# Query, key and value projected transposed for two tiles at once, with the rotary step done in place in PSUM

### What does this kernel compute?

```python
h = einsum('bct,bcd->bdt', x, weights[condition])      # 32x32 mix inside each sequence
q = h @ Wq.T    # 32 heads of 16
k = h @ Wk.T    # 8 heads of 16, shared by 4 query heads each
v = h @ Wv.T
q = q * cos + rotate_half(q) * sin                     # the same for k
scores = q @ k.T / 4 + causal mask
x1 = x + softmax(scores) @ v @ Wo.T
# then a gated expert layer and a merged feed-forward layer
out = x1 + ffn(cond2(x1))
```

### Which lines change?

Both tiles of a pair lie side by side in `hT`, and the projection has the weights as its stationary operand and the 256 tokens of the pair as the moving one. Six outputs of 128 rows (k, v and four parts of q) come out with the head dimension on the partitions, the first halves of all heads in the upper 64 partitions and the second halves in the lower 64 (the host permutes the rows of the weights for that). The rotary step is four VectorE instructions for k and four for each half of q; it reads and writes the bank in PSUM. So q and k need no transposes, and v is copied to SBUF and transposed with two identity products. The transposed probabilities of the odd units go to `b_s`, so that two units' transposes stand together, and the values of two units after them. The orders of work on all engines are rewritten, the output projection of pair k moves into the body of pair k, and the prologue has all four main products of the fused weight. Three of the four low parts of `w2b2` go from GpSimd to VectorE; the condition weights of the second tile are loaded through GpSimd's queue. The diff, cut to its core:

```diff
@@ -139,28 +136,28 @@
         b_pt, b_o = b_po[:, 0:512], b_po[:, 512:1024]
         b_out = [b_out0, b_out1]
 
-        def projected(n, t):
-            return b_po if (n, t) == (0, 1) else b_qkv
+        b_q = [b_qkv[:, 0:512], b_qkv[:, 512:1024]]
+
+        def rope_bank(j):
+            return (b_q[0][:, 0:2 * P], b_q[1], b_q[0])[j]
 
...
+        def probs_bank(u):
+            return b_pt if u % 2 == 0 else b_s
 
...
-            def rope_sum(n, t):
-                pool.wait_ge(sm["rope_terms"], 3 * (2 * n + t) + 3)
-                nc.gpsimd.tensor_tensor(qk[:, :, :], rope_cos[:, :, :], rope_sin[:, :, :],
-                                        ALU.add).then_inc(sm["roped"], 1)
-
...
+            def value_high(n):
+                act.wait_ge(sm["kv_done"], n + 1)
+                nc.scalar.copy(vT[:, :], b_q[0][:, 2 * P:4 * P]).then_inc(sm["v_copied"], 1)
+
+            def value_copy(n):
+                act.wait_ge(sm["vT"], n + 1)
                 if n > 0:
-                    act.wait_ge(v_scr[t], 16 * n)
-                nc.scalar.copy(vst[:, t, :], projected(n, t)[:, D + P:D + 2 * P]).then_inc(sm["v_out"], 1)
-
...
+            def k_high(n):
+                act.wait_ge(sm["roped"], 3 * n + 1)
+                nc.scalar.copy(kT_hi[:, :, :].rearrange("p t n -> p (t n)"), rope_bank(0)).then_inc(sm["kT_h"], 1)
+
+            def q_high(n, j):
+                act.wait_ge(sm["roped"], 3 * n + j + 1)
+                if n > 0 and j == 1:
+                    act.wait_ge(sm["scored"], unit(n - 1, UNITS - 1) + 1)
+                nc.scalar.copy(QT_hi[:, :, 2 * (j - 1):2 * j, :],
+                               rope_bank(j).rearrange("p (r b s) -> p b r s", r=2, s=S)).then_inc(sm["qT_h"], 1)
+
...
             def mix_low(n, t):
                 dve.wait_ge(sm["hT_h"], 2 * n + t + 1)
-                low(hT_lo[:, t].rearrange("p c n -> p (c n)"), b_mix[:, :],
-                    hT_hi[:, t].rearrange("p c n -> p (c n)"), sm["hT_l"])
-
-            heads = (D + P) // HD
-            half = HD // 2
-
-            def rope_cosines(n, t):
-                dve.wait_ge(sm["q_done"], 2 * n + t + 1)
-                dve.wait_ge(sm["v_out"], 2 * n + t + 1)
-                if n > 0 or t > 0:
-                    dve.wait_ge(sm["roped"], 2 * n + t)
-                q = projected(n, t)[:, 0:D + P].rearrange("p (h d) -> p h d", d=HD)
-                c_out = rope_cos[:, :, :].rearrange("p c (h d) -> p (c h) d", d=HD)
-                nc.vector.tensor_tensor(c_out, q, cos.unsqueeze(1).broadcast_to([P, heads, HD]),
+                low(hT_lo[:, :, t], b_mix[:, :].rearrange("p (c n) -> p c n", c=C), hT_hi[:, :, t], sm["hT_l"])
+
+            def rope(n, j):
+                if j == 0:
+                    dve.wait_ge(sm["kv_done"], n + 1)
+                    dve.wait_ge(sm["v_copied"], n + 1)
+                else:
+                    dve.wait_ge(sm["q_done"], 2 * n + j)
+                if (n, j) == (0, 0):
+                    dve.wait_ge(sm["const_in"], 16)
+                elif n > 0 or j > 0:
+                    dve.wait_ge(sm["roped"], 3 * n + j)
+                runs = 8 if j == 0 else 16
+                terms = 3 * (3 * n + j)
+
+                def spread(a):
+                    return a[:, 0:S * runs].rearrange("p (b s) -> p b s", s=S)
+
+                src = spread(rope_bank(j))
+                low_rows, high_rows = slice(0, P // 2), slice(P // 2, P)
+                for to, of in ((low_rows, high_rows), (high_rows, low_rows)):
+                    nc.vector.tensor_tensor(spread(rope_sin)[to], src[of],
+                                            sin[to].unsqueeze(1).broadcast_to([P // 2, runs, S]),
+                                            ALU.mult).then_inc(sm["rope_terms"], 1)
+                dve.wait_ge(sm["rope_terms"], terms + 2)
+                nc.vector.tensor_tensor(src, src, cos.unsqueeze(1).broadcast_to([P, runs, S]),
                                         ALU.mult).then_inc(sm["rope_terms"], 1)
-
-            def rope_sines(n, t):
-                q = projected(n, t)[:, 0:D + P].rearrange("p (h d) -> p h d", d=HD)
-                s_out = rope_sin[:, :, :].rearrange("p c (h d) -> p (c h) d", d=HD)
-                for lo, hi in ((0, half), (half, 0)):
-                    nc.vector.tensor_tensor(s_out[:, :, lo:lo + half], q[:, :, hi:hi + half],
-                                            sin[:, lo:lo + half].unsqueeze(1).broadcast_to([P, heads, half]),
-                                            ALU.mult).then_inc(sm["rope_terms"], 1)
-
-            def rope_add(n, t):
-                dve.wait_ge(sm["rope_terms"], 3 * (2 * n + t) + 3)
-                if n > 0 or t > 0:
-                    dve.wait_ge(sm["qT"], 2 * n + t)
-                nc.vector.tensor_tensor(qk[:, :, :], rope_cos[:, :, :], rope_sin[:, :, :],
-                                        ALU.add).then_inc(sm["roped"], 1)
-
...
+            def k_low(n):
+                dve.wait_ge(sm["kT_h"], n + 1)
+                low(kT_lo[:, :, :], rope_bank(0).rearrange("p (t n) -> p t n", t=2), kT_hi[:, :, :], sm["kT_l"])
+
...
 
-            def project_q(n, t, part):
-                if part == 0:
-                    pe.wait_ge(sm["hT_l"], 2 * n + t + 1)
-                    if n > 0:
-                        pe.wait_ge(sm["qT_l"], 2 * n + t)
-                last = split_product(projected(n, t)[:, 0:D],
-                                     [(hT_hi[:, t, c], hT_lo[:, t, c], wqkv_hi[:, c, 0:D], wqkv_lo[:, c, 0:D])
-                                      for c in (2 * part, 2 * part + 1)], part == 0, part == 1)
-                if part == 1:
-                    last.then_inc(sm["q_done"], 1)
-
-            def project_kv(n, t):
-                if n > 0:
-                    pe.wait_ge(sm["kT_l"], 2 * n + t)
-                else:
-                    pe.wait_ge(sm["hT_l"], t + 1)
+            def project(n, dst, at):
                 for c in range(C):
-                    if (n, t) == (0, 0):
+                    if n == 0 and at == D:
                         pe.wait_ge(sm["wqkv_l"], c + 1)
-                    last = split_product(projected(n, t)[:, D:QKV],
-                                         [(hT_hi[:, t, c], hT_lo[:, t, c], wqkv_hi[:, c, D:QKV], wqkv_lo[:, c, D:QKV])],
-                                         c == 0, c == C - 1)
-                last.then_inc(sm["kv_done"], 1)
-
-            def transpose_qk(n, t):
-                pe.wait_ge(sm["roped"], 2 * n + t + 1)
-                if (n, t) == (0, 0):
+                    cols = slice(at, at + P)
+                    last = split_product(dst, [(wqkv_hi[:, c, cols], wqkv_lo[:, c, cols],
+                                                hT_hi[:, c].rearrange("p t n -> p (t n)"),
+                                                hT_lo[:, c].rearrange("p t n -> p (t n)"))], c == 0, c == C - 1)
+                return last
+
+            def project_kv(n):
+                pe.wait_ge(sm["hT_l"], 2 * n + 2)
+                if n > 1:
+                    pe.wait_ge(sm["x1_sum"], 2 * (n - 2) + 1)
+                elif n == 1:
+                    pe.wait_ge(sm["qT_l"], 2)
+                project(n, b_q[0][:, 0:2 * P], D)
+                project(n, b_q[0][:, 2 * P:4 * P], D + P).then_inc(sm["kv_done"], 1)
+
+            def project_q(n, j):
+                if j == 2:
+                    pe.wait_ge(sm["kT_l"], n + 1)
+                elif n > 1:
+                    pe.wait_ge(sm["x1_sum"], 2 * (n - 2) + 2)
+                for half in range(2):
+                    last = project(n, rope_bank(j)[:, 2 * P * half:2 * P * half + 2 * P], P * (2 * (j - 1) + half))
+                last.then_inc(sm["q_done"], 1)
+
+            def transpose_v(n):
+                pe.wait_ge(sm["v_copied"], n + 1)
+                if n == 0:
                     pe.wait_ge(sm["const_in"], 16)
-                if (n, t) == (0, 1):
-                    pe.wait_ge(sm["qT_l"], 1)
-                    pe.wait_ge(sm["kT_l"], 1)
-                nc.tensor.transpose(b_qkv[:, D:D + P], qk[:, REP, :], ident).then_inc(sm["kT"], 1)
-                for r in range(REP):
-                    last = nc.tensor.transpose(b_qkv[:, P * r:P * r + P], qk[:, r, :], ident)
-                last.then_inc(sm["qT"], 1)
+                else:
+                    pe.wait_ge(sm["oT_l"], 2 * (n - 1) + 1)
+                for t in range(2):
+                    last = nc.tensor.transpose(b_o[:, P * t:P * t + P], vT[:, P * t:P * t + P], ident)
+                last.then_inc(sm["vT"], 1)
...
             def scores(k, u):
                 t = u // 2
                 if u % 2 == 0:
                     pe.wait_ge(sm["kbd_l"], 2 * (2 * k + t + 1))
-                    pe.wait_ge(sm["kbd_h"], 2 * k + t + 1)
-                    pe.wait_ge(sm["qT_l"], 2 * k + t + 1)
-                if unit(k, u) > 0:
+                    if t == 0:
+                        pe.wait_ge(sm["kbd_h"], 2 * k + 2)
```

(254 more changed lines are left out.)

459 lines of the change are left out of this document (185 added, 274 removed).

### What did one profiled run look like?

How to read it: one execution, slowest core, us unless ns; L and a number is a source line. 1 busy time by engine, 2 the same in 40 slices (tenths; PEclk the granted TensorE clock), 3 DMA queues, 4 the chain that set the end, 5 groups by cost and what they waited for, 6 DMA issues and landing times.

```text
span 306.1 us, 6113 instructions
## 1 busy us (share of the span) xinstructions
PE 296.4 (97%) x2146; PEld 268.0 (88%) x2146; DVE 197.8 (65%) x496; ACT 141.9 (46%) x359; POOL 151.6 (50%) x138
## 2 busy tenths in 40 slices
PE   6999999899999999999999999999999998999995
PEld 6677888789998999999898989899898997898995
DVE  1696765866566855866486755875486755675463
ACT  1465666554536372554436362636335352725120
POOL 1046667586625563466535572466545663552100
PEclk9999999999999999999999999999999999999999
DMA  7962420402032300411041301321040101303001
GB/s 238 409 246 29 164 55 2 115 13 51 3 90 70 86 4 10 149 49 44 0 120 41 85 3 44 114 52 41 2 120 36 19 0 46 85 0 105 36 34 69
DMA packets 33711, 22.02 MB, mean 72 GB/s; under 512 B 21650, under 2 KB 27922, under 8 KB 33298
## 3 DMA queue, kind: packets, MB, share of 16 engines
q1 hardware_dynamic: 32146, 16.11, 19.2%
q10 hardware_dynamic: 1536, 5.53, 4.7%
HBM read 16.39 MB, written 5.24 MB: 71 GB/s over the span
## 4 chain that ended last, share of the span: by engine, by line
PE 90%; DVE 4%; DMA 2%; ACT 1%; POOL 1%; issue 1%; DVEq 0%; ACTq 0%
PE b_out L973 31%; PE b_qkv L973 25%; PE b_s L973 8%; PE b_po L1065 5%; PE b_po L1049 5%; PE b_mix L983 4%; PE b_out L1135 2%; PE b_qkv L1020 2%; DMA afbf_sb<-afbf_dram 2%; PE b_out L1146 2%; PE b_out L1133 1%; PE b_po L973 1%; PE b_out L1125 1%; DVE rope_sin L639 1%; ACT Kbd_hi L447 1%
## 5 line engine op out<-in xcount | busy, mean ns | idle before, releaser
L297 POOL TENSOR_TENSOR wqkv_raw<-wqkv_raw,rowmax 128x512 f32<-128x512 f32 x32 | 33.6, 1051 | 56.1 <-DVE rowmax L667 56.1
L973 PE MATMUL b_out<-fw_hi,wfull_hi 128*128 128x324 f32 x208 | 49.7, 312 | 0.0
L302 POOL TENSOR_TENSOR wqkv_raw<-wqkv_raw,rowinv 128x512 f32<-128x512 f32 x32 | 33.6, 1050 | 24.6 <-DVE rowinv L675 24.6
L973 PE MATMUL b_qkv<-wqkv_hi,hT_hi 128*128 128x256 f32 (+1 forms) x120 | 40.8, 340 | 0.0
L973 PE MATMUL b_qkv<-wqkv_lo,hT_hi 128*128 128x256 f32 (+1 forms) x120 | 40.7, 339 | 0.0
L973 PE MATMUL b_qkv<-wqkv_hi,hT_lo 128*128 128x256 f32 (+1 forms) x120 | 40.6, 339 | 0.0
L447 ACT ACTIVATE Kbd_hi<-kT_hi,const 128x128 fp32r<-128x128 f32 x128 | 39.3, 395 | 0.0
L461 ACT ACTIVATE wqkv_raw<-wqkv_raw 128x512 f32<-128x512 f32 x32 | 20.2, 632 | 36.7 <-POOL wqkv_raw L297 36.7
L973 PEld LDWEIGHTS b_out<-fw_hi,wfull_hi 128*128 128x128 f32 x208 | 35.8, 188 | 0.7 <-issue 0.2
L314 POOL TENSOR_TENSOR Kbd_lo<-kT_lo,const 128x512 fp32r<-128x512 f32 x32 | 32.6, 1041 | 0.0
L973 PE MATMUL b_out<-fw_lo,wfull_hi 128*128 128x324 f32 x104 | 32.2, 310 | 0.0
(11 more groups left out here) (193 smaller groups left out, 752.3 us busy)
## 6 DMA issues: line engine op xcount, KB each, us to landing
xt<-x_dram SPq DMA_DIRECT2D x16, 256.0 KB, 3.0
wfull<-xT_dram SPq DMA_DIRECT2D x8, 512.0 KB, 3.5
out_dram<-afbf_sb SPq DMA_DIRECT2D x16, 256.0 KB, 2.1
wqkv_raw<-wqkv_dram ACTq DMA_DIRECT2D x4, 384.0 KB, 6.0
w2b_raw<-w2b_dram ACTq DMA_DIRECT2D x1, 1280.0 KB, 10.0
afbf_sb<-afbf_dram ACTq DMA_DIRECT2D x1, 1024.0 KB, 5.7
wfull<-wf_dram ACTq DMA_DIRECT2D x1, 1024.0 KB, 6.8
v_scratch<-vst SPq DMA_DIRECT2D x16, 64.0 KB
```

What stands on the lines that cost most here:

```text
L297: nc.gpsimd.tensor_tensor(att[:, u % 2], att[:, u % 2], m, ALU.subtract).then_inc(sm["shifted"], 1)
L302: nc.gpsimd.tensor_tensor(att[:, u % 2], att[:, u % 2], r, ALU.mult).then_inc(sm["normed"], 1)
L973: last = nc.tensor.matmul(dst, a, b, start=(first and c == 0 and n == 0), stop=(final and c == len(chunks) - 1 and n == 2))
```

### How long did it take before?

| what | value |
|---|---|
| median of 3 runs | 308.08 us (307.97 to 308.57) |
| the profiled execution's own time | 308.17 us |
| span of its profile | 306.1 us |
| TensorE (PE) busy | 296.4 us, 97% of the span, 2146 products |
| weight loads (PEld) busy | 268.0 us, 88% |
| VectorE (DVE) busy | 197.8 us, 65% |
| ScalarE (ACT) busy | 141.9 us, 46% |
| GpSimd (POOL) busy | 151.6 us, 50% |
| from 115 to 150 us | PE 35.00 of 35 us, DVE 23.67, ACT 16.41, POOL 19.17 |
| from 0 to 60 us | PE 55.80 of 60 us |
| from 255 us to the end | PE 45.62 of 51 us |
| one identity transpose (L1020) by itself | 0.27 us |
| granted TensorE clock | 1.00 of full speed |

### Did it help?

Slower: a run takes 5.5% more time than it did.

The changed kernel takes 325.1 us (324.31 to 325.77, 4 runs) where the kernel before takes 308.13 us (4 runs beside it): a ratio of 1.0547, 95% interval 1.0521 to 1.0573. It is slower by 17 us. The profiled execution has a span of 322.6 us, 16.5 us more than before.

The account below looks back on a forecast made before the run. The prediction took TensorE to bound the kernel and summed 308.1 us - 7 (transposes) - 2 (fewer block changes) + 2 (waits and prologue) = 301 us, with a range of 296 to 308 us.

Parts of the forecast that it names:

- The projections cost the same on TensorE: TensorE, per pair: 24 products each of 512 and 256 columns, 8.6 us, become 72 of 256, again 8.6 us.
- Eight transposes less and fewer changes between kinds of work save about 9 us of TensorE: TensorE: ten transposes a pair become two, 7.0 us less over eight pairs; fewer score/value block changes save about 2 us.
- The rotary step takes 7.2 us of VectorE in a pair, 29 us more over the kernel: VectorE: 7.2 us a pair where its multiplies took 3.6 us, 29 us more over the kernel, some 75% busy.
- TensorE's waits for it cost 1 us in all, and the prologue another 1 us: 1 us for q's second half waiting for k's low part; 1 us for VectorE's added prologue work before first scores.
- The strongest way to the other side: TensorE waits for rotary chain and masks 1.5 us a pair, 12 in all; prologue loses 2 us: 313 us; slower: 0.11.

### Why was the prediction wrong?

The main cause of the measured outcome, 325.1 us instead of 308.1 us, is the rotary step on VectorE. It has four dependent instructions for each of its three pieces, 7.3 us in each of the eight pairs of tiles, and it makes VectorE's queue the chain that TensorE waits for, in the prologue, in body 0 and in every steady pair. With the sine multiplies and the sum left out and all else of the change in place, the kernel takes 298.6 us instead of 325.1 us; with the sum alone left out it takes 310.8 us.

In what follows the period is the time from the first mask of the scores of one pair to that of the next.

- *The projections cost the same on TensorE.* Right: products of 256 columns start 0.12 us apart, as forecast.
- *Eight transposes less and fewer changes between kinds of work save about 9 us of TensorE.* Right in sum. With the sines and the sum left out the new order took 298.6 us against 308.1 us, 9.5 us less; TensorE was busy for 286.8 us against 296.4 us, and the period was 32.56 us against 33.70 us. How the saving divides between the transposes and the changes between kinds of work wasn't measured.
- *The rotary step takes 7.2 us of VectorE in a pair, 29 us more over the kernel.* Right on the step itself: 7.3 us. But VectorE's busy time rose by 41.0 us. In a steady pair 1.4 us of the rise are two kinds of tiny instructions that now last until a GpSimd instruction ends, and the prediction had no term for them.
- *TensorE's waits for it cost 1 us in all, and the prologue another 1 us.* Wrong, and this is the step that failed. They cost 26.5 us. Of the 25.6 us between the two spans (322.6 and 297.0 us), 13.3 us had gathered when the scores of pair 2 were first masked (102.16 against 88.86 us). Another 12.4 us came in the five periods from there to pair 7: four of 34.85 instead of 32.56 us, and the last of 34.84 instead of 31.66 us.
- *The strongest way to the other side was waits of 1.5 us in a pair and 2 us of the prologue, 313 us.* The mechanism was the right one, and both sizes were too small: TensorE's gaps are 2.0 us in 35 in the steady stretch, and the prologue and the first two bodies lost over 13 us.

The prediction failed in how it priced a wait. It had VectorE at some 75% (measured 74%) and looked at one wait only, that of the second half of q for the low part of k. It put all waits of this kind at 1 us in the whole kernel; this one alone was 0.73 us in every steady pair. But from the first rotary multiply of k to the gated hidden state VectorE has 13.3 us of work in one queue without a break, and the largest steady wait (1.12 us) came at the end of it, in front of a small transpose that stands ahead of the values in TensorE's queue. In a body with less TensorE work to cover it the same queue cost more: 3.1 us in the prologue, where three low parts of the merged output weights that GpSimd had made before also stood in it, and 4.0 us in body 0.

Three rivals remain to be weighed.

- *The new order of work.* It isn't at fault by itself, since with the three instructions left out it took 298.6 us, less than the kernel before. The kernel before, with four more VectorE multiplies for every tile in its own order, took 341.8 us, more than the changed kernel, though its VectorE was busy for less time in a period (26.9 against 28.1 us). So neither order bears such work at that place. Whether another order of VectorE's queue would hide the rotary step better wasn't tried.
- *VectorE blocked by GpSimd.* It is blocked in every steady pair (a multiply-add of 8 elements took 0.82 us instead of 0.21 us). But with this one and the comparison before it left out the kernel still took 321.8 us, and its period fell only by 0.46 us, which is about the work that was left out of the tile where nothing was blocked. The Trainium skill's page "SBUF — State Buffer", section "Who interferes with whom", says that VectorE shares a pair of ports with GpSimd as an exclusive lock, and that a VectorE instruction with two inputs in SBUF contends with a GpSimd instruction that reads SBUF. By that rule, the trace agrees: the multiply-add, which has two inputs in SBUF, ended at 181.69 us, about where the first of the two GpSimd products that began at 180.64 us ended (2.03 us for both).
- *The clock.* After the wait of 4.0 us the granted clock was 0.58 of full speed over 4 us, a mix of the two levels 1.2 and 2.4 GHz. With identity products put into the two long waits it stayed at 1.00 there and the kernel took 322.9 us, 2.2 us less, though TensorE did no useful work more. So it is a small part of the loss, and it came with the waits. The Trainium skill's page "TensorE: Matmul & The Clock Gate", section "What's actually happening", has the clock follow how busy TensorE has been; the trace agrees, with 1.00 in the 4 us of the wait and 0.58 in the 4 us behind it.

The 13.3 us ahead of pair 2 are thus accounted for in the main: TensorE's waits of 3.1, 4.0, 1.5 and 1.1 us, none of which is there with the sines and the sum left out, make 9.7 us, and the clock some 2.7 us. What the three low parts of the merged weights add to the wait of the prologue isn't isolated. With them still on VectorE and the three rotary instructions left out, that wait was gone; putting them back on GpSimd wasn't tried.

### What carries over to other kernels?

When TensorE is full and another engine at 65%, the spare 35% isn't room: follow that engine's queue from the input it gets from TensorE to the last result that TensorE needs, add up everything that stands in it, and compare that with the TensorE work in between. As long as the queue is shorter, work added to it costs little. Once it is longer, the work costs most of its length. Here, in a steady pair, the sums of 1.83 us cost 1.40 us, while the sine multiplies of 3.6 us under them cost only 0.89 us (periods of 34.85, 33.45 and 32.56 us). A change that saved 9.5 us of TensorE lost 26.5 us to that queue. A cheap test is to leave the moved instructions out: it tells in one run what the rest of the change is worth.

### What did the runs show of the hardware?

- A VectorE multiply of 64 partitions by 512 elements took 689 ns, nearly the same as the 700 ns of 128 by 512 (423 against 432 ns for 256 elements). Splitting this work by partitions gave no time back.
- An identity product of 128 columns in float32 that isn't marked as a transpose was recorded as two instructions and took some 0.22 us (24 of them 5.5 us); marked as a transpose it took 0.11 us from start to start.
- A VectorE instruction over 8 elements took 1.03 us in place of 0.22 us when GpSimd had begun an instruction of 1.07 us just before it.
